# A two-layer sandwich kernel: normalise on VectorE instead of ScalarE, keep the residual in f32, re-order the mask pieces and re-route the residual's DMAs

**Profile.** The page is one execution under the profiler, slowest core; times in us unless marked ns, Lnnn a source line. Parts: engine busy times, 40 slices in busy tenths (PEclk is TensorE's granted clock), DMA queues, the critical chain, the costliest instruction groups (busy, mean ns, idle before and its releaser), DMA issues.

```text
span 1694.6 us, 26745 instructions; the slowest of 8 cores (1675.0 to 1694.6 us)
## 1 busy us (share of the span) xinstructions
PE 1113.6 (66%) x9240; PEld 868.9 (51%) x9240; DVE 566.2 (33%) x861; ACT 403.8 (24%) x1185; POOL 95.4 (6%) x128
## 2 busy tenths in 40 slices
PE   0122219898998998989311311799999999999500
PEld 0011107676776776767210100577777777777400
DVE  1355445545555555553543343100000000000741
ACT  1324412121222222212324324122222222222200
POOL 1000000000000000000000000000000000000323
PEclk9999999999999999999655555799999999999855
DMA  8820225866678676661323225424324324424397
GB/s 194 285 100 1 50 88 137 195 173 183 172 175 194 180 188 170 170 148 54 125 74 100 75 74 122 78 51 82 70 51 78 73 51 76 76 51 100 136 319 289
DMA packets 40000, 212.08 MB, mean 125 GB/s; under 512 B 4850, under 2 KB 4866, under 8 KB 23490
## 3 DMA queue, kind: packets, MB, share of 16 engines
q0 software_dynamic: 16400, 109.62, 30.6%
q1 hardware_dynamic: 21026, 83.96, 15.0%
q10 hardware_dynamic: 2448, 16.78, 2.8%
HBM read 244.47 MB, written 25.17 MB: 159 GB/s over the span
## 4 chain that ended last, share of the span: by engine, by line
PE 48%; DVE 18%; DMA 18%; issue 8%; ACT 6%; DVEq 1%; POOL 0%; POOLq 0%; ACTq 0%; SPq 0%
PE pm L382 39%; DMA mring<-mw 13%; DVE psj_i L310 4%; PE pt L219 3%; DVE wmb L353 3%; DVE sums_h L263 2%; ACT xbst L278 2%; DMA y<-fm 2%; PE pm L219 2%; ACT mo L547 2%; PE pm L396 2%; DMA mo<-x 1%; DVE cmp L573 1%; DVEq L692 1%; ACT junk L533 1%
## 5 line engine op out<-in xcount | busy, mean ns | idle before, releaser
L382 PE MATMUL pm<-wmb,fm 128*128 128x256 bf16 x8192 | 951.8, 275 | 38.9 <-DVE zfm L597 0.7
L382 PEld LDWEIGHTS pm<-wmb,fm 128*128 128x128 bf16 x8192 | 790.9, 99 | 177.3 <-issue 80.8
L402 ACT ACTIVATE mo<-pm 128x256 bf16<-128x256 f32 x256 | 98.3, 384 | 814.0 <-PE pm L389 435.5
L310 DVE TENSOR_REDUCE psj_i<-mring 128x32 int32<-128x1024 int32 x128 | 156.2, 1220 | 220.7 <-DMA mring<-mw 214.3
L219 PE MATMUL pt<-identb,xbst 128*128 128x128 bf16 x264 | 47.2, 289 | 185.3 <-ACT xbst L278 175.8
L188 DVE TENSOR_REDUCE st_d<-acc_s 128x1 f32<-128x16 f32 x8 | 1.4, 170 | 490.2 <-ACT junk L410 489.5
L353 DVE TENSOR_TENSOR wmb<-wmb,bmpj 128x4096 bf16<-128x4096 bf16 x32 | 141.6, 4425 | 11.6 <-DMA wmb<-bw 8.4
L219 PEld LDWEIGHTS pt<-identb,xbst 128*128 128x128 bf16 x264 | 22.7, 115 | 209.7 <-issue 209.6
L410 ACT ACTIVATE junk<-pm 128x256 bf16<-128x256 f32 x256 | 98.3, 384 | 24.1 <-ACT mo L402 0.7
L219 PE MATMUL pm<-identb,mo 128*128 128x128 bf16 x152 | 27.3, 289 | 49.4 <-ACT mo L547 44.1
L225 DVE COPY fm<-pt 128x512 bf16<-128x512 bf16 x72 | 30.6, 425 | 81.4 <-PE pt L219 81.1
(11 more groups left out here) (134 smaller groups left out, 486.9 us busy)
## 6 DMA issues: line engine op xcount, KB each, us to landing
mring<-mw SPq DMA_DIRECT2D x128, 512.0 KB, 5.4
wmb<-bw POOLq DMA_DIRECT2D x32, 1024.0 KB, 10.0
wmb<-bu POOLq DMA_DIRECT2D x32, 1024.0 KB, 7.7
mo<-x POOLq DMA_DIRECT2D x12, 1024.0 KB, 26.6
xst<-x SPq DMA_DIRECT2D x10, 1024.0 KB, 6.1
fm<-xmid POOLq DMA_DIRECT2D x8, 1024.0 KB, 7.9
y<-fm ACTq DMA_DIRECT2D x8, 1024.0 KB, 16.0
wmb<-x SPq DMA_DIRECT2D x6, 1024.0 KB, 6.8
```

The costliest lines, as they stand in the source:

```text
L310: return e.tensor_reduce(out=psj_i32[:, (j % 2) * 256 + pc * 32:(j % 2) * 256 + (pc + 1) * 32], in_=mring[idx % 2][:, :].rearrange("p (g w ...
L382: return e.matmul(bank[0:128, 0:NS], fm[:, k * 1024 + i * 128:k * 1024 + i * 128 + 128], wmb[j % 2][:, k * NS:(k + 1) * NS], start=(k == 0 ...
L402: return e.activation(out=mo[:, i * 4096 + j * NS:i * 4096 + (j + 1) * NS], in_=bank[0:128, 0:NS], func=AF.Identity, accum_out=acc_s[:, i ...
```

**Old kernel.**

| What | Before |
|---|---|
| runs | 1,695.82 and 1,729.09 us, median 1,712.46 us |
| profiled execution | 1,696.19 us, its slowest core's span 1,694.6 us |
| first stage (normalise x) | 0 to 254 us, TensorE clock 1.00 |
| second stage (layer 0) | 254 to about 785 us, TensorE busy 484 of 531 us |
| third stage (residual, normalise, gate) | about 785 to 1,076 us, clock 0.72, then 0.50 |
| fourth stage (layer 1) | 1,076 to 1,583 us, TensorE busy 488 of 507 us |
| last stage (add `xmid`, store `y`) | 1,583 to 1,695 us |
| one copy of a transposed group out of PSUM | 0.59 us on ScalarE, 0.43 us on VectorE |
| from one group of four transposes to the next | 0.86 us in the first stage, 0.86 to 0.89 us in the third |
| DMA rate from 54 to 101 us, mostly loads of x | 245 GB/s |
| one DMA issue on ScalarE's queue (`ebias_b`) | 0.41 us |

**Reference program.**

```python
bm = mask.reshape(Nb, 32, Kb, 32).sum(axis=(1, 3)) > 0        # 128 x 128 blocks
w = (weight.reshape(Nb, 32, Kb, 32) * bm[:, None, :, None]).reshape(4096, 4096)

# layer 0, x is [8192, 4096] f32
x = x + _layernorm(_layernorm(x) @ w.T + bias)
# layer 1
h = _layernorm(x)
one_hot = jax.nn.one_hot(argmax(h @ gate_w.T + expert_bias), 4)
z = einsum('nh,erh->ner', h, lora_A)                           # rank 8, 4 experts
delta = einsum('ner,ehr,ne->nh', z, lora_B, one_hot)
x = x + _layernorm(h @ W_up.T + delta)
```

**Patch.** Both applies move from ScalarE's `activation` to VectorE's `tensor_scalar`. In the third stage the copies out of PSUM all go to ScalarE with two PSUM buffers (before: ScalarE and VectorE in turn, six buffers). `xmid` is f32 instead of bf16, stored through ScalarE's DMA queue and loaded through SyncE's (before: both through GpSimd's, converting). All eight mask pieces of tile 0 come behind chunk 1, those of tile 1 behind chunk 3. Layer 1's weight tiles swap their two buffers, so that tile 0 goes where the third stage holds no x, and the last stage uses the other buffer for chunks 1 and 7.

```diff
-    d_xmid = nc.dram_tensor("xmid", [T, D], BF16, kind="Internal").ap()
+    d_xmid = nc.dram_tensor("xmid", [T, D], F32, kind="Internal").ap()
...
-                    return e.activation(
+                    return e.tensor_scalar(
                         out=xbst[:, h * HALF:(h + 1) * HALF],
-                        in_=ap_slot, func=AF.Identity,
-                        scale=rqP2[:, pr * 2:pr * 2 + 1],
-                        bias=rqP2[:, pr * 2 + 1:pr * 2 + 2])
-                ap = E("scalar", fa, waits=[t_r, t_qq, half_toks[h][1],
-                                            (tr_done.get(c - 1) or [None])[-1]], inc="sA")
+                        in0=ap_slot,
+                        scalar1=rqP2[:, pr * 2:pr * 2 + 1],
+                        scalar2=rqP2[:, pr * 2 + 1:pr * 2 + 2],
+                        op0=ALU.mult, op1=ALU.add)
+                ap = E("vector", fa, waits=[t_r, t_qq, half_toks[h][1],
+                                            (tr_done.get(c - 1) or [None])[-1]], inc="sV")
...
         rec_p2_chunk(0)
-        rec_mask_pieces(0, range(0, 4))
         rec_p2_chunk(1)
-        rec_mask_pieces(0, range(4, 8)); rec_mask_cvt(0)
+        rec_mask_pieces(0); rec_mask_cvt(0)
...
         rec_p2_chunk(3)
+        rec_mask_pieces(1); rec_mask_cvt(1)
         rec_p2_chunk(4)
         rec_p2_chunk(5)
+        rec_mask_gbm(1)
         rec_p2_chunk(6)
         rec_p2_chunk(7)
-        rec_mask_pieces(1); rec_mask_cvt(1)
-        rec_mask_gbm(1)
...
-                xm_tok[(i, h)] = E("gpsimd", lambda e, i=i, h=h, ap_slot=slots[h][0]: e.dma_start(
+                xm_tok[(i, h)] = E("scalar", lambda e, i=i, h=h, ap_slot=slots[h][0]: e.dma_start(
...
-                ap = E("scalar", lambda e, h=h, pr=pr, xb4=xb4, ap_slot=slots[h][0]: e.activation(
+                ap = E("vector", lambda e, h=h, pr=pr, xb4=xb4, ap_slot=slots[h][0]: e.tensor_scalar(
...
-            tr_done[("p4", i)] = transpose_chunk(
-                i, ap, src=xb4, slots_l=pt + pm_tr, evac_eng="alt",
-                extra_w=[ev_tok[JN * TC - 1], tr_done[TC - 1][-1]])
+            tr_done[("p4", i)] = transpose_chunk(i, ap, src=xb4)
...
-        rec_weight_casts(0, i_bu, extra_waits=wmb0_p4_free)
+        rec_weight_casts(0, i_bu, par=1, extra_waits=[attn_last])
...
-                td[h] = E("gpsimd", fdx, waits=xw[h] + [xm_tok[(i, h)]],
-                          inc="dP%d" % ((2 * i + h) % 4), amt=16)
+                td[h] = E("sync", fdx, waits=xw[h] + [xm_tok[(i, h)]],
+                          inc=semn, amt=16)
```

More of the change, by code:

```diff
@@ L125, in build_program @@
         pk = [psum(f"pk{b}", [128, 256], F32) for b in range(2)]
-        pm_tr = [p[:, :].bitcast(BF16) for p in pm]
         sems = {n: st.enter_context(nc.semaphore(n))
@@ L204, in build_program, with transpose_chunk @@
         tr_state = {"seq": 0, "evtok": {}}
-        def transpose_chunk(i, t_apply, src=None, evac_eng="scalar", slots_l=None, extra_w=()):
+        def transpose_chunk(i, t_apply, src=None, evac_eng="scalar"):
             src = src if src is not None else xbst
-            slots_l = slots_l or pt
-            ns = len(slots_l)
             toks = []
@@ L212, in transpose_chunk @@
                 seq = tr_state["seq"]
-                slot = slots_l[seq % ns]
-                w = [t_apply, tr_state["evtok"].get(seq - ns), t_consts] + list(extra_w)
+                slot = pt[seq % 2]
+                w = [t_apply, tr_state["evtok"].get(seq - 2), t_consts]
                 t_tr = None
@@ L227, in fe @@
                         in_=slot[0:128, 0:512].rearrange("p (a b) -> p a b", b=128))
-                ee = evac_eng if evac_eng != "alt" else ("scalar" if g % 2 == 0 else "vector")
-                t_ev = E(ee, fe, waits=[t_tr],
-                         inc="sA" if ee == "scalar" else "sV")
+                t_ev = E(evac_eng, fe, waits=[t_tr],
+                         inc="sA" if evac_eng == "scalar" else "sV")
                 tr_state["evtok"][seq] = t_ev
@@ L336, in rec_mask_gbm, with rec_weight_casts, fd @@
             bm_tok[j] = E("vector", fb, waits=[t_g, t_const, wm_tok.get(j - 2)], inc="sV")
-        def rec_weight_casts(j, hbm, extra_waits=()):
+        def rec_weight_casts(j, hbm, extra_waits=(), par=None):
+            par = (j % 2) if par is None else par
             toks = []
             for hh in range(2):
-                def fd(e, j=j, hh=hh, hbm=hbm):
-                    return e.dma_start(out=wmb[j % 2][:, hh * 4096:(hh + 1) * 4096],
+                def fd(e, j=j, hh=hh, hbm=hbm, par=par):
+                    return e.dma_start(out=wmb[par][:, hh * 4096:(hh + 1) * 4096],
                                       in_=hbm[j, :, hh * 4096:(hh + 1) * 4096])
@@ L346, in rec_weight_casts @@
                                      wm_tok.get(j - 2)] + list(extra_waits) if hh == 0 else [],
-                              inc="dW%d" % (j % 2), amt=16))
+                              inc="dW%d" % par, amt=16))
             cast_tok[j] = toks[1]
@@ L373, in rec_mains @@
                      tr_done[i][-1] if phase == 3 else None,
-                     (zfm_toks[TC - 1] if (phase == 5 and j == 0) else None),
                      ev_tok.get(seq - 4),
@@ L379, in rec_mains, with fmm @@
                 mm = None
+                wpar = (j + (1 if phase == 5 else 0)) % 2
                 for k in range(KC):
-                    def fmm(e, j=j, i=i, k=k, bank=bank):
+                    def fmm(e, j=j, i=i, k=k, bank=bank, wpar=wpar):
                         return e.matmul(bank[0:128, 0:NS],
                                         fm[:, k * 1024 + i * 128:k * 1024 + i * 128 + 128],
-                                        wmb[j % 2][:, k * NS:(k + 1) * NS],
+                                        wmb[wpar][:, k * NS:(k + 1) * NS],
                                         start=(k == 0), stop=False)
@@ L529, in build_program @@
                 trh[h] = E("vector", fr, waits=[td[h], t_tmp, t_const], inc="sV")
-                xm_tok[(i, h)] = E("gpsimd", lambda e, i=i, h=h, ap_slot=slots[h][0]: e.dma_start(
+                xm_tok[(i, h)] = E("scalar", lambda e, i=i, h=h, ap_slot=slots[h][0]: e.dma_start(
                     out=d_xmid[i * 128:(i + 1) * 128, h * HALF:(h + 1) * HALF], in_=ap_slot),
-                    waits=[trh[h]], inc="dP%d" % (4 + (2 * i + h) % 4), amt=16)
+                    waits=[trh[h]], inc=store_sem(), amt=16)
                 tq = E("scalar", lambda e, ap_slot=slots[h][0], sl=sl: e.activation(
@@ L546, in build_program @@
             for h in range(2):
-                ap = E("scalar", lambda e, h=h, pr=pr, xb4=xb4, ap_slot=slots[h][0]: e.activation(
[L548 to L551, removed]
+                ap = E("vector", lambda e, h=h, pr=pr, xb4=xb4, ap_slot=slots[h][0]: e.tensor_scalar(
+                    out=xb4[:, h * HALF:(h + 1) * HALF], in0=ap_slot,
+                    scalar1=rqP4[:, pr * 2:pr * 2 + 1],
+                    scalar2=rqP4[:, pr * 2 + 1:pr * 2 + 2],
+                    op0=ALU.mult, op1=ALU.add),
                     waits=[t_r3, t_q3, hts[h][1],
-                           r1_tok.get(i - 1)], inc="sA")
+                           r1_tok.get(i - 1)], inc="sV")
             apply4_tok[i] = ap
-            tr_done[("p4", i)] = transpose_chunk(
-                i, ap, src=xb4, slots_l=pt + pm_tr, evac_eng="alt",
-                extra_w=[ev_tok[JN * TC - 1], tr_done[TC - 1][-1]])
-            zw = [tr_done[("p4", i)][-1], tr_done[("p4", i)][-2], t_ag,
-                  z_tok.get(i - 2), bm_tok.get(JN - 2 + (i % 2))]
+            tr_done[("p4", i)] = transpose_chunk(i, ap, src=xb4)
+            zw = [tr_done[("p4", i)][-1], t_ag, z_tok.get(i - 2),
+                  bm_tok.get(JN - 2 + (i % 2))]
             mmz = None
@@ L591, in build_program @@
             seq = tr_state["seq"]
-            slot = (pt + pm_tr)[seq % 6]
+            slot = pt[seq % 2]
             t_zt = E("tensor", lambda e, slot=slot: e.transpose(
                 slot[0:32, 0:128], zpb[:, :], identb[:, :]),
-                waits=[t_zp, tr_state["evtok"].get(seq - 6),
-                       ev_tok[JN * TC - 1]], inc="sT")
+                waits=[t_zp, tr_state["evtok"].get(seq - 2)], inc="sT")
             t_ze = E("vector", lambda e, i=i, slot=slot: e.tensor_copy(
@@ L619, in build_program @@
                         (tr_done.get(("p4", i + 1)) or [None])[-1],
-                        (tr_done.get(("p4", i + 1)) or [None, None])[-2],
                         apply4_tok.get(i + 1)]
@@ L625, in build_program @@
                         xm_tok[(last_w0, 1)], xd4_tok[(last_w0, 0)], xd4_tok[(last_w0, 1)]]
-        rec_weight_casts(0, i_bu, extra_waits=wmb0_p4_free)
+        rec_weight_casts(0, i_bu, par=1, extra_waits=[attn_last])
         for j in range(JN):
             if j + 1 < JN:
-                rec_weight_casts(j + 1, i_bu,
-                                 extra_waits=[attn_last] if j + 1 == 1 else ())
```

(7 more changed lines are left out.)

**Predicted.** TensorE bounds the two matmul stages, left unchanged; elsewhere it waits on a serial chain per chunk (first, third stages) or DMA (last). Terms 26 - 7 + 6 + 10 = 35 us off 1696 gave 1660 us, range 1636 to 1690.

**Effect.** New time over old: 0.979, so faster.

The kernel after takes 1661.4 us (median of 9 runs) against 1698.0 us (median of 8) for the kernel before; the ratio is 0.979, with a 95% interval of 0.978 to 0.980. The profiled execution took 1661.6 us, its slowest core's span was 1660.0 us. In some executions of either kernel the cores of one die show a lower clock and the time is some per cent longer (1690.9 us after, 1729.1 before); the ratios, the totals of the experiments and the stage times are those of the other executions.

The account below looks back on a forecast made before the run.

Parts of the forecast that it names:

- The apply on VectorE takes about 1.4 us a half and saves 26 us over 16 chunks.: First and third stages' serial chain: apply 1.4 us a half instead of 2.09, with a shorter hop 26 us over 16 chunks.
- The shorter hop: First and third stages: a little time saved per chunk besides the apply's 1.4 us, within the 26 us; no separate size.
- Moving the mask pieces saves about 6 us.: First stage: keeping tile 0's mask pieces out of the first x loads should save about 6 us.
- In the third stage ScalarE gives 7 us back by two DMA issues per chunk.: Third stage: two DMA issues ahead of ScalarE's squares, 0.41 us each, cost about 7 us over 8 chunks.
- hidden under the transposes: Third stage: the copies hide under 0.86 us of transposes, so no cost was counted for them.
- The last stage gains 14 us by its bytes, of which I count 10, because f32 reads may slow it.: Last stage: early issue on SyncE, 29.4 MB at 322 GB/s in 91 us, end about 98 instead of 112; 10 us counted.
- The way to a slower kernel: VectorE's apply takes 2.3 us and the last stage falls to 245 GB/s: about 1710 us; chance of slower 0.08.

**Why the prediction was right, and where its terms were not.**

The prediction said 1660 us, the kernel takes 1661.4. By stage it came close: it counted 19 us for the first stage (half of the apply's 26, and 6 for the mask pieces), 6 for the third (the other half, less 7 for store issues) and 10 for the last, and 18.9, 4.1 and 9.0 us were measured. Inside the stages the mechanisms it named are at work, but the terms were off and their errors cancelled, which is luck. The main cause of the outcome is the first stage, which ends 18.9 us earlier (251.2 to 232.3 us, median of the cores), because VectorE does the apply in the serial chain of each chunk: with the mask pieces in the order of before, the stage already ended at 233.9 us, 17.3 us earlier. The last stage gives 9.0 us, the third 4.1 us.

- **"The apply on VectorE takes about 1.4 us a half and saves 26 us over 16 chunks."** The duration was right: 1.35 us, so an apply is 1.41 us shorter per chunk, 22.6 us over 16. The shorter hop that made it 26 did not show: the apply starts 0.15 us after the statistics on ScalarE and 0.18 us on VectorE. In the first stage forecast and result look alike, 13 and 12.5 us (with the apply put back on ScalarE there, the stage ends at 244.8 us), but for another reason. 5.1 of these 12.5 us belong to something the prediction did not see: with apply and copies on one engine, both signal by one semaphore, the fourth transpose of each group of four waits on three semaphores instead of four, and groups follow each other after 0.75 us instead of 0.86. With the apply still on VectorE but signalling by a semaphore of its own, the spacing was 0.86 us again and the stage ended at 237.4 us. The shorter apply itself is left with 7.4 us of its 11.3, since a faster chain waits longer for mask pieces (25.6 us against 21.8).
- **"Moving the mask pieces saves about 6 us."** This term was right alone and wrong in the sum. With the apply on ScalarE the move is worth 6.4 us, with the apply on VectorE 1.6 us, little above the scatter: when the move alone was undone in the kernel after, the first stage ended at 233.9 instead of 232.3 us. A chain that reaches tile 0's pieces earlier waits longer for them, 27.1 us for all pieces against 21.8 with the slow apply, and the last piece of tile 0 is reduced at 94.6 us with the fast apply and at 93.5 with the slow one. The step that failed is adding two savings that end at the same DMA.
- **"In the third stage ScalarE gives 7 us back by two DMA issues per chunk."** The mechanism was right and the size was 4.6 us: with `xmid` in bf16 again and both its DMAs on GpSimd's queue the seven chunks took 210.9 us instead of 215.5. A store issue on ScalarE's queue took 0.33 us there and not 0.41, and the prediction counted eight chunks where seven lie between the marks. The apply saved 9.9 us over the seven chunks (2.87 instead of 4.28 us each), as its duration says. The prediction had the copies, now all on ScalarE, hidden under the transposes; seven of eight are, but the last one of a chunk takes 0.59 us instead of 0.42, 1.2 us in all. With the apply put back on ScalarE the chunks took 221.4 us, only 5.9 us more, because the list of waits works the other way here: this stage's copies run on ScalarE, and an apply there shares their semaphore.
- **"The last stage gains 14 us by its bytes, of which I count 10, because f32 reads may slow it."** It gained 9.0 us. The mechanism was right, and both parts are larger than forecast: with f32 loads left on GpSimd's queue the stage took 111.7 us, with bf16 loads there 102.0 us, and with f32 loads on SyncE's 93.5. So issuing the loads ahead of GpSimd's adds gives 18.2 us, and f32 takes back 9.7 us, a price measured on GpSimd's queue alone. Why f32 costs that much was not tried. In this kernel the two come together: the Trainium skill, "DMA: Bandwidth & Descriptors", section "SWDGE vs HWDGE vs iDMA", says that only GpSimd's queue can convert a type on the way, and no run here tried it on another.
- **The way to a slower kernel**, an apply as slow as the reduce (2.3 us) and a last stage at 245 GB/s, did not come about: the apply took 1.35 us, and from the first store to the end the DMA moved 328 GB/s at a share of 0.97.

**What to carry to other kernels.**

In a serial chain, price a link by what ends the wait behind it: two savings ahead of the same DMA are not added, and a table of four runs (neither, each, both) shows the overlap. When a link changes its engine, look at the semaphores of what consumes it, since a producer that shares its semaphore with the next one shortens every wait list behind it. A load that is recorded behind an engine's own work on that engine's queue waits for the work, so moving it to an idle queue can pay even when the move doubles the bytes read: here 18.2 us against 9.7.

**What the runs showed of the hardware that was not expected.**

- One more semaphore in the wait list of one transpose in four costs about 0.11 us per group of four, with nothing else to wait for (0.75 to 0.86 us): 5.1 us over 64 groups, after the waits for mask pieces took some of it back. In the third stage, with the copies on ScalarE, only every other group was faster; why was not tried.
- VectorE's instructions take longer beside GpSimd's adds. In the kernel after a scaling that takes 1.35 us alone took 4.69 us beside an add, and an f32 add on VectorE 5.95 us instead of 2.29:

```profile
1576.76 4.05 POOL L663 TENSOR_TENSOR fm<-fm,mo 128x2048 f32<-128x2048 f32 x1 [19.94 <-DVE st_d L198]
...
1577.20 4.69 DVE L605 TENSOR_SCALAR mo<-mo,rq 128x4096 bf16<-128x4096 bf16 x1 [0.33 <-ACT junk L407]
...
1588.55 1.35 DVE L605 TENSOR_SCALAR mo<-mo,rq 128x4096 bf16<-128x4096 bf16 x1 [0.18 <-DVE rq L199]
1589.15 4.65 POOL L663 TENSOR_TENSOR fm<-fm,mo 128x2048 f32<-128x2048 f32 x1 [1.12 <-DMA fm<-xmid]
1589.99 5.95 DVE L663 TENSOR_TENSOR xst<-xst,mo 128x2048 f32<-128x2048 f32 x1
```

  The scaling and the second add end 1.08 and 2.14 us after GpSimd's add, so most of their time fits a wait for its end. In the kernel before all scalings took 1.35 us, and the adds fell on other work of VectorE. After the change the loads land earlier, adds fall into VectorE's scaling on five of the eight cores, and the first store of `y` comes 29.4 us after the last matmul instead of 22.8. The slowed scaling is not the reason by itself: on the three cores where every scaling takes 1.35 us, that store comes after 32.2 to 32.4 us. Its delay probably costs time at the end, since on the core with the earliest first store (25.9 us) the stage takes 90.1 us, and 93.0 to 94.2 us on the seven others; no run tried it. The Trainium skill, "SBUF — State Buffer", section "SBUF: two separate sides", has the two engines share a pair of ports that one of them holds for a whole instruction. The trace roughly agrees: 3.61 us were left of the add when the scaling started, and with its own 1.35 that makes 4.96 us, where 4.69 were measured.
